# VectorE's closing steps and results taken one group of heads earlier, the projection in four pieces, new planned durations, and two blocks closed among the experts

### What does this kernel compute?

```python
x = x + L0_xattn(layernorm(x), ctx, ctx, mask, ...)     # 16 heads of 16
x = x + L0_ffn(layernorm(x), ...)                       # 8 experts with a capacity
x = x + L1_xattn(layernorm(x), ctx, ctx, ...)           # causal, 16 heads of 16
x = x + L1_ffn(layernorm(x), ...)

def L1_ffn(x, Wm, bm, expert_emb, W1, b1, W2, b2, Wo, bo):   # H=8 heads of 32, E=16, K=2, I=128
    h = x @ Wm + bm
    t = h.reshape(bs * L_ * H, HD)
    w = softmax(t @ expert_emb)
    topw, topi = top_k(w, 2)
    hmid = gelu(einsum('td,edi->tei', t, W1) + b1, approximate=False)
    eo = einsum('tei,eio->teo', hmid, W2) + b2
    sel = take_along_axis(eo, topi[:, :, None], axis=1)
    comb = (sel * topw[:, :, None]).sum(axis=1)
    return comb.reshape(bs, L_, d) @ Wo + bo
```

### What does the change do?

Block 2 is no longer closed within the attention: there only its fetch, invert, keep, load and divide are left, and the rest is done in groups 2 to 45 of the experts. In the experts, VectorE takes the closing steps of group g+1 after its work of group g, and adds a piece of the projected result after e = 3 and 6 and not 5 and 8. The output projection is issued in four pieces of one half each (e = 3, 4, 6, 7) in place of two whole ones (e = 3, 6). Block 3's steps move: out, stats, mean, root and norm one to three groups earlier, exp, gates and send one to three later. The plan of the attention has other durations for several steps.

```diff
--- before.py
+++ after.py
@@ -1053,17 +1053,19 @@
                     last.then_inc(proj, 1)
 
 
-CLOSED_IN_ATTENTION = 3
+CLOSED_IN_ATTENTION = 2
 GATES = 19
 ON_DVE = (0, 1, 4, 9, 13)
 LOWEST = 3e38
 POOL_STEPS = ("fetch", "keep", "load", "divide", "root", "norm", "send") + tuple(
     f"gate{n}" for n in range(GATES) if n not in ON_DVE)
 ACT_EMPTIES = ("turn0", "turn1", "hidden0", "hidden1", "gates")
-CHAIN = (("fetch", 5500), ("invert", 600), ("keep", 2900), ("load", 6000), ("divide", 2600), ("out0", 970), ("out1", 970),
-         ("stats0", 760), ("stats1", 760), ("mean", 420), ("root", 1700), ("norm", 2800), ("turn0", 1000), ("turn1", 1000),
+COMPARES = (2, 6, 7, 11, 15)
+CHAIN = (("fetch", 5800), ("invert", 700), ("keep", 3200), ("load", 9000), ("divide", 2900), ("out0", 970), ("out1", 970),
+         ("stats0", 760), ("stats1", 760), ("mean", 420), ("root", 1900), ("norm", 5600), ("turn0", 1000), ("turn1", 1000),
          ("hidden0", 1850), ("hidden1", 1850), ("logits", 1950), ("exp", 620)
-         ) + tuple((f"gate{n}", 760 if n in ON_DVE else 1400) for n in range(GATES)) + (("gates", 1000), ("send", 800))
+         ) + tuple((f"gate{n}", 760 if n in ON_DVE else 1800 if n in COMPARES else 1450) for n in range(GATES)
+                   ) + (("gates", 1000), ("send", 800))
 EMPTYING = {"logits": 1450}
 
 
@@ -1077,11 +1079,11 @@
             steps[g].append((j, name))
 
     if CLOSED_IN_ATTENTION < 3:
-        put(2, out0=3, out1=5, stats0=4, stats1=6, mean=6, root=6, norm=8, turn0=10, turn1=12, hidden0=14, hidden1=16,
-            logits=20, exp=21, gates=44, send=44, **{f"gate{n}": 22 + n for n in range(GATES)})
-    put(3, fetch=8, invert=13, keep=13, load=18, divide=26, out0=49, out1=51, stats0=50, stats1=52, mean=52, root=52,
-        norm=54, turn0=56, turn1=58, hidden0=60, hidden1=62, logits=77, exp=77, gates=89, send=89,
-        **{f"gate{n}": 78 + n // 2 for n in range(GATES)})
+        put(2, out0=2, out1=4, stats0=3, stats1=5, mean=5, root=5, norm=5, turn0=10, turn1=12, hidden0=14, hidden1=16,
+            logits=20, exp=21, gates=44, send=45, **{f"gate{n}": 22 + n for n in range(GATES)})
+    put(3, fetch=8, invert=13, keep=13, load=18, divide=26, out0=48, out1=50, stats0=49, stats1=51, mean=51, root=51,
+        norm=51, turn0=56, turn1=58, hidden0=60, hidden1=62, logits=77, exp=78, gates=91, send=92,
+        **{f"gate{n}": 79 + n // 2 for n in range(GATES)})
     return steps
 
 
@@ -2128,9 +2130,9 @@
                     if e > 1:
                         dve.wait_ge(summed, sums_by(i, c) - E2 + e)
                     V.tensor_tensor(to[:], to[:], weighed_[e % 2][:], ALU.add).then_inc(summed, 1)
-                if i and c == 0 and e in (5, 8):
-                    result(i - 1, 0 if e == 5 else 1)
-                for j, name in steps[g]:
+                if i and c == 0 and e in (3, 6):
+                    result(i - 1, 0 if e == 3 else 1)
+                for j, name in steps[g + 1] if g + 1 < GROUPS_ else ():
                     if name in Closing.HALVES:
                         tail.take(dve, j, name, po[:])
                     else:
@@ -2165,18 +2167,18 @@
                                             start=True, stop=True)
                 last.then_inc(down, 1)
 
-            def project(i, piece, emptied):
-
-                pe.wait_ge(summed, sums_by(i, DC - 1))
-                if i or piece:
-                    pe.wait_ge(added, i * PIECES + piece)
-                pe.wait_ge(tail.taken, emptied)
-                for j in range(2):
-                    at = (piece * 2 + j) * P
-                    for c in range(DC):
-                        last = nc.tensor.matmul(po[:, j * D:(j + 1) * D], acc[i % 2][c][:, at:at + P], hw.wo[:, c, :],
-                                                start=c == 0, stop=c == DC - 1)
-                last.then_inc(projected, 1)
+            def project(i, piece, j):
+
+                if j == 0:
+                    pe.wait_ge(summed, sums_by(i, DC - 1))
+                    if i or piece:
+                        pe.wait_ge(added, i * PIECES + piece)
+                at = (piece * 2 + j) * P
+                for c in range(DC):
+                    last = nc.tensor.matmul(po[:, j * D:(j + 1) * D], acc[i % 2][c][:, at:at + P], hw.wo[:, c, :],
+                                            start=c == 0, stop=c == DC - 1)
+                if j == 1:
+                    last.then_inc(projected, 1)
 
             done, emptied = 0, 8 * CLOSED_IN_ATTENTION
             for g in range(GROUPS_):
@@ -2184,9 +2186,11 @@
                 raise_(g)
                 if g:
                     lower(g - 1)
-                if i and c == 0 and e in (3, 6):
-                    project(i - 1, 0 if e == 3 else 1, emptied)
-                    done += 1
+                if i and c == 0 and e in (3, 4, 6, 7):
+                    if e in (3, 6):
+                        pe.wait_ge(tail.taken, emptied)
+                    project(i - 1, e // 6, (e - 3) % 3)
+                    done = (i - 1) * PIECES + e // 6 + 1
                 for ahead in range(4):
                     for j, name in steps[g + ahead] if g + ahead < GROUPS_ else ():
                         part = Closing.PARTS.get(name, 0) - 1 - ahead
@@ -2198,7 +2202,8 @@
                             emptied = 8 * j + Closing.HALVES[name] + 1
             lower(GROUPS_ - 1)
             for piece in range(PIECES):
-                project(NB - 1, piece, emptied)
+                for j in range(2):
+                    project(NB - 1, piece, j)
 
 
 _STACKS = [kind + part for kind in "qk" for part in ("_first", "_other")]
@@ -2217,7 +2222,7 @@
     d["out_rows"] = out.rearrange("a t d -> (a t) d")
     fast = Path("f", list(range(FAST_FROM, KT)), 4, 2, row=True)
     full = Path("a", list(range(KT)), 4, 3, masked=True)
-    causal = Path("c", list(range(KT)), 4, 3, causal=True, tails=range(CLOSED_IN_ATTENTION))
+    causal = Path("c", list(range(KT)), 4, 3, causal=True, tails=range(CLOSED_IN_ATTENTION + 1))
     with ExitStack() as ctx:
         m = place_shared(nc, ctx)
         with ExitStack() as first:
```

### Where does the old version spend its time?

The page is one execution under the profiler, slowest core; times in us unless marked ns, Lnnn a source line. Parts: engine busy times, 40 slices in busy tenths (PEclk is TensorE's granted clock), DMA queues, the critical chain, the costliest instruction groups (busy, mean ns, idle before and its releaser), DMA issues. The chain is left out here.

```text
span 1524.2 us, 19209 instructions
## 1 busy us (share of the span) xinstructions
PE 1182.0 (78%) x6868; PEld 418.1 (27%) x6870; DVE 830.9 (55%) x1222; ACT 800.4 (53%) x1294; POOL 275.9 (18%) x320
## 2 busy tenths in 40 slices
PE   6886898882652915488998898998879887878897
PEld 4452222221651603122332222222211122221122
DVE  2545777750340235567768887787206654445654
ACT  3342677781000102154565666676668875566776
POOL 2000000000214150032223332033340102005100
PEclk9987899996765967577999999999989999998999
DMA  5663122113402522341532242222029437041550
GB/s 189 212 205 83 56 64 63 53 49 106 143 0 74 152 55 83 126 119 45 121 69 59 52 90 53 53 54 51 18 62 218 96 71 164 1 99 27 118 125 14
DMA packets 102615, 133.08 MB, mean 87 GB/s; under 512 B 25785, under 2 KB 84320, under 8 KB 98424
## 3 DMA queue, kind: packets, MB, share of 16 engines
q1 hardware_dynamic: 96696, 119.56, 30.6%
q0 software_dynamic: 5824, 12.30, 3.3%
HBM read 93.72 MB, written 40.51 MB: 88 GB/s over the span
## 5 line engine op out<-in xcount | busy, mean ns | idle before, releaser
L1752 ACT ACTIVATE t_prob<-t_s 128x512 f32<-128x512 f32 (+4 forms) x848 | 418.5, 564 | 201.0 <-PE t_s L1875 198.3
L1800 DVE TENSOR_REDUCE t_part_max<-t_m 128x2 f32<-128x1024 f32 (+3 forms) x448 | 440.4, 1031 | 141.2 <-PE t_m L1933 87.8
L2099 ACT ACTIVATE x_hm<-x_pu,x_b 128x1024 f32<-128x1024 f32 x256 | 271.1, 1110 | 96.9 <-PE x_pu L2152 96.8
L1893 PE MATMUL t_o<-t_prob,t_vo 128*32 128x512 f32 (+4 forms) x1696 | 217.2, 586 | 8.9 <-ACT t_prob L1752 5.1
L2152 PE MATMUL x_pu<-x_h,x_w 32*128 32x512 f32 x1024 | 155.1, 676 | 34.3 <-ACT x_hm L2099 31.0
L1875 PE MATMUL t_s<-q,k 98*128 98x512 bf16 (+8 forms) x592 | 172.1, 376 | 6.6 <-ACT t_prob L1752 6.4
L2124 DVE SCALAR_TENSOR_TENSOR x_we<-x_pe,x_b,x_wb 128x512 f32<-128x512 f32 x120 | 90.0, 750 | 156.6 <-PE x_pe L2163 156.3
L2163 PE MATMUL x_pe<-x_hm,x_w 128*32 128x512 f32 x1024 | 143.4, 633 | 6.0 <-DVE x_we L2124 4.8
L1933 PE MATMUL t_m<-k,q 48*128 48x512 bf16 (+4 forms) x640 | 111.3, 368 | 39.8 <-DVE t_part_max L1800 19.0
L2130 DVE TENSOR_TENSOR x_acc<-x_acc,x_we 128x512 f32<-128x512 f32 x120 | 91.1, 759 | 4.1
L1875 PE MATMUL t_s<-q,fast_k 99*128 99x512 bf16 (+3 forms) x256 | 79.0, 395 | 3.4 <-ACT t_prob L1752 3.2
(11 more groups left out here) (227 smaller groups left out, 1161.8 us busy)
## 6 DMA issues: line engine op xcount, KB each, us to landing
x_wb<-w_t SPq DMA_DIRECT2D x128, 256.0 KB, 12.2
sums<-t_osb SPq DMA_DIRECT2D x32, 256.0 KB, 2.1
q<-q_first SPq DMA_DIRECT2D x64, 96.0 KB, 2.3
q<-q_other SPq DMA_DIRECT2D x64, 96.0 KB, 2.4
k_other<-a_parts SPq DMA_DIRECT2D x12, 384.0 KB
f_w<-in_L_ffn_W SPq DMA_DIRECT2D x16, 256.0 KB, 3.4
a_mraw<-in_mask_Bx1xSxS_bk POOLq DMA_DIRECT2D x4, 800.5 KB, 6.6
k_first<-a_parts SPq DMA_DIRECT2D x12, 256.0 KB
```

The lines of the kernel that those rows point to most:

```text
L1752: nc.scalar.activation(prob[w % path.pbufs][0:rows, h, c:], scores[r % RING][0:rows, c:], ACT.Exp, scale=DH ** -0.5).then_inc(s.ring_free, 1)
L1800: nc.vector.tensor_reduce(part_max[:, :, pair, t, part], mx[g % 2][:, :, 0:end - c], AXIS.X, ALU.max).then_inc(s.taken, 1)
L1893: last = nc.tensor.matmul(out[32 * head:32 * head + 32, c:], vo[path.turn[u] % 2][0:rows, kt, head, :], prob[w % path.pbufs][0:rows, h, c: ...
L2099: nc.scalar.activation(hm[n % HB][:], pu[n % RING][:], ACT.Gelu, bias=hw.b1[:, e:e + 1]).then_inc(active, 1)
```

### How fast was the old version?

| | |
|---|---|
| time, median of 3 | 1522.34 us (1522.33 to 1530.73) |
| profiled execution, its own time | 1525.74 us |
| its span | 1524.2 us |
| TensorE busy / granted clock | 1182.0 us (78%) / 0.88 |
| VectorE / ScalarE / GpSimd busy | 830.9 / 800.4 / 275.9 us |
| second attention ends, experts begin | about 1131 us, 1134 us |

### Did it help?

New time over old: 0.9691, so faster.

| | before | after |
|---|---|---|
| time, median | 1526.53 us (1522.33 to 1536.40, 4 runs) | 1480.15 us (1474.11 to 1488.55, 4 runs) |
| ratio, 95% interval | | 0.9691 [0.9613, 0.9769] |
| span of the profiled execution | 1524.2 us | 1473.8 us |
| second attention, first t_prob to last t_osb copy | 487.6 us | 466.4 us |
| experts, first Gelu to the end | 386.8 us | 356.3 us |

The kernel is 3.1% faster. In the two profiled executions the stages account for all of it: 21.2 us less in the attention and 30.5 us less in the experts are 51.7, and the second attention happened to start 1.3 us later, which leaves the 50.4 us between the spans. The attention's gain has two parts, the closing of block 2 that is gone and the new durations; the experiments set them apart.

A forecast was written before the change was run, and what follows sets the result against it. ScalarE's Gelu pairs were taken to pace the experts, with TensorE's hold-ups above that. From 1522 us, 28 for the experts and 13 for the attention gave 1481; predicted 1480 us, between 1466 and 1497.

The forecast's parts named there:

- What sets the pace: Experts: ScalarE's two Gelus of 2.12 us with 0.26 between pairs, about 2.38 a group; the rest is TensorE held up.
- The waits of block 3's closing: Experts: VectorE's steps one group earlier and the moved steps remove waits; block 3's closing loses about 28 of 43 us.
- The output projection: Experts: costs 7.1 us a block, three times; four pieces at 0.75 make 3.0, so 12 us go.
- Block 2's closing as a cost: Experts: eight pieces at 0.75, some 3 us for exp and table loads, 3 for small pieces and interference; together 12 us.
- The experts in sum: Experts stage: a gain of about 28 us, with block 2's closing counted against the savings.
- The attention: Block 2's closing leaves 1060 to 1100 us, where ScalarE was busy 23.04 of 40 us; 13 us go.
- The mis-sized term: Plan of the attention: its new durations may give or take 2 us for blocks 0 and 1.
- The strongest way to a slower kernel: Experts: block 2's VectorE steps wait for GpSimd, holding the group's weighing; 58 us come back, 1539 us; slower given 0.02.

### Why was the prediction right?

The main cause of the measured gain is the order of work in the experts. With that order alone, block 2 and the attention's plan left as they were, the kernel took 1491.72 us beside 1526.37 for the kernel before, a ratio of 0.9784 [0.9746, 0.9821]; that is 33 to 35 of the 46 us. The two other parts share the rest: closing block 2 among the experts, given the new order, took about 5 us off the time, and the new durations about 6, both near the runs' own spread.

What the old order did shows at block 3's output projection in the two traces. TensorE fills the shared bank x_po, VectorE empties it, TensorE fills it again. Before:

```profile
1263.95 1.13 PE L1233 MATMUL x_po<-wo,w_num 128*128 128x256 f32 x4
1267.21 0.75 DVE L2124 SCALAR_TENSOR_TENSOR x_we<-x_pe,x_b,x_wb 128x512 f32<-128x512 f32 x1 [2.38 <-PE x_pe L2163]
1268.00 0.69 DVE L2130 TENSOR_TENSOR x_acc<-x_acc,x_we 128x512 f32<-128x512 f32 x1
1268.61 0.68 DVE L1265 TENSOR_TENSOR x<-x,x_po 128x512 f32<-128x512 f32 x1
1269.43 1.10 PE L1233 MATMUL x_po<-wo,w_num 128*128 128x256 f32 x4 [2.29 <-DVE x L1265]
```

and after:

```profile
1251.24 1.13 PE L1235 MATMUL x_po<-wo,w_num 128*128 128x256 f32 x4
1252.78 0.68 DVE L1267 TENSOR_TENSOR x<-x,x_po 128x512 f32<-128x512 f32 x1
1254.37 1.13 PE L1235 MATMUL x_po<-wo,w_num 128*128 128x256 f32 x4
```

Before, the bank is full at 1265.08 us; VectorE, idle for 2.38 us up to 1267.21, has the next group's weighing first in its order and begins to empty the bank only at 1268.61, and TensorE has stood still for 2.29 us. After, VectorE begins 0.41 us behind the end of the filling, and TensorE does not wait.

Point by point:

- **What sets the pace.** The prediction said that ScalarE's pairs of Gelus, 2.12 us with 0.26 between, set the pace of the experts, and that all above that is TensorE held up. Right: the Gelus' busy time is 271.1 us in both kernels, the quiet gap 0.26 in both, and the idle time ahead of them fell from 96.9 to 67.7 us.
- **The waits of block 3's closing.** Its delays to ScalarE were to fall by 28 of 43 us. They fell from 42.8 to 13.4, so by 29.4. Most of that is VectorE taking the closing steps one group ahead: with this alone undone, and two closings in the stage, the experts took 397.3 us in place of 356.3 and the kernel 1519.15 us. The moved step numbers (the norm, exp, the last gates) are a smaller part: with them alone undone the experts took 369.9 us and the kernel 1487.67.
- **The output projection.** Issued in four pieces and not two, it was to cost 12 us less: 21.3 became 9.0, so 12.3. With the two whole pieces and the later adding of their results put back alone, the experts took 13.5 us more and the kernel took 1490.98 us, 10.8 more.
- **Block 2's closing as a cost.** Put at 12 us; its delays add up to 14.2. (With block 2 closed in the attention and the new order kept, the whole stage took 348.6 us, only 7.7 less than 356.3; that execution lost 3.6 us more behind the last pair of Gelus.) It needs the new order: moved with the old one it made the kernel slower, 1549.36 us, since it stalled as block 3's did.
- **The experts in sum.** 28 us were forecast, 30.5 measured (386.8 to 356.3).
- **The attention.** 13 us were forecast for block 2's closing going, from the share of time that ScalarE was busy there. The runs with the old planned durations put it at 12.0: 473.9 and 477.4 us with block 2's closing out of it, 487.6 and 487.7 with it in.
- **The mis-sized term.** The new durations of the plan were to "give or take 2 us". They were worth about 10 us of the attention (475.7 on average with the old ones, 466.0 with the new, block 2's closing out in all), and 6.2 us of the median time. The trace of before already had TensorE's wait for GpSimd's norm at 8.0 us and for its divide at 7.6 in the attention, three times each; two closings' worth of them was there to be won, and the prediction did not look at that line. The written norm of 2800 ns stood against 4.8 us measured.
- **The strongest way to a slower kernel.** VectorE's gate steps, earlier in its order, were to wait for GpSimd and hold the running group. It did not happen: in the stretch of block 3's gate steps ScalarE's gaps exceed the pace by 1.5 us in sum, against 1.3 before, and the 6.3 us that TensorE's wait for the last gate step cost before are gone.

That the forecast of 1480 us and the median of 1480.15 agree to 0.2 us is luck; the four runs span 14 us, and the terms do not agree so well: the attention came out 8 us better than forecast, the spans differ by 50.4 us and not by 41, and the median of before was 1522 in the first three runs and 1526.5 with four. What is not luck is that each term of the experts came within 3 us.

The three parts of the order are nearly additive in the experts' time. One group ahead (41.0), the projection's halves (13.5) and the moved step numbers (13.6), each undone alone, make 68.1 us; the experts with two closings took 421.9 us in the old order and 356.3 in the new, 65.6 less.

### What carries over to other kernels?

Where two engines share one buffer, look in each engine's own program order for who does its part a step late: VectorE had time enough here (before, it was busy for 202 of the experts' 387 us), and a one-line move of its steps took 41 us off a stage. Move work into a stage only when that stage's order can take it without waits: the same move was worth about 5 us with the new order (2.6 by the stages of the profiled executions, near the noise) and cost 23 us (1549.36 beside 1526.37) with the old. In a plan made from written durations, compare each written number with the trace first: GpSimd's norm was written as 2.8 us and took 4.8.

### What did the runs show of the hardware?

- **A wait of TensorE can cost more than itself.** With VectorE's steps put back one group, a wait of 2.29 us ended at 1303.86 us; from 1305 to 1308 us the granted clock was 0.54, and the sixteen matmuls from 1304.89 on took 3.76 us in place of 2.21. An equal wait that ended at 1296.66 us was followed by full clock (1.00 from 1298 to 1303 us), so it is not so behind every wait: of the seven waits of 2.20 to 2.35 us for the bank in this run's experts, four were followed by the lower clock within 6 us. What decides it, no run here shows. Over the experts the granted clock was 0.93 before, 0.92 with two stalling closings, 0.94 with VectorE's steps put back one group and 0.98 after.
- **VectorE's add did not end before GpSimd's.** In the kernel after, GpSimd's two bias adds of 128x1024, back to back, and VectorE's add of the same time:

```profile
1372.12 4.67 POOL L2081 TENSOR_TENSOR x<-x,x_bo 128x1024 f32<-128x1024 f32 x2
1372.29 5.07 DVE L2132 TENSOR_TENSOR x_acc<-x_acc,x_we 128x512 f32<-128x512 f32 x1
1378.16 1.20 PE L2165 MATMUL x_pe<-x_hm,x_w 128*32 128x512 f32 x8 [2.98 <-DVE x_we L2126]
```

  In the groups around it the add takes 0.69 us; here it took 5.07. TensorE then waited 2.98 us, and the raising matmuls behind took 2.09 us in place of 1.14; together that makes most of the gap of 4.08 in ScalarE's rows. A single GpSimd add was nearly free: it stretched VectorE's to 2.29 us, and ScalarE's next gap was 0.32 us where 0.26 is the quiet one:

```profile
1270.43 2.36 POOL L2081 TENSOR_TENSOR x<-x,x_bo 128x1024 f32<-128x1024 f32 x1
1271.05 2.29 DVE L2132 TENSOR_TENSOR x_acc<-x_acc,x_we 128x512 f32<-128x512 f32 x1
```

  The Trainium skill, page "SBUF — State Buffer", section "SBUF: two separate sides", says that a VectorE operation with two SBUF inputs and a GpSimd operation that reads SBUF exclude each other for the whole instruction. By that rule, this trace agrees: VectorE's add ended 0.57 us behind the end of the second GpSimd add, and 0.55 us behind that of the single one. Setting the two bias adds apart was not tried.
- **Two table switches on ScalarE cost their loads and nothing more.** In the kernel after, from the end of a Gelu at 1333.83 us to the next at 1337.08 are 3.25 us, in which stand two loads of 1.28 and an exp of 0.63. The Trainium skill, page "ScalarE: Activation LUTs", section "What ACT_TABLE_LOAD costs", gives 1.283 us a load, as here, and a further drain of about 1.38 us for every switch. No such drain shows in this trace.
